# Query stores issued by ScalarE a step later, the next context loaded in a batch's fourth step, side work behind the context products

### What does this kernel compute?

```python
B, Lq, _ = q.shape                      # q = x: (8, 100, 128); k = v = context: (8, 1444, 128)
qh = (q @ W_qs).reshape(B, Lq, N_HEAD, K_DIM)
kh = (k @ W_ks).reshape(B, k.shape[1], N_HEAD, K_DIM)
vh = (v @ W_vs).reshape(B, v.shape[1], N_HEAD, V_DIM)
attn = jnp.einsum('bqhd,bkhd->bhqk', qh, kh) / temperature
attn = jax.nn.softmax(attn, axis=-1)
out = jnp.einsum('bhqk,bkhd->bqhd', attn, vh).reshape(B, Lq, N_HEAD * V_DIM)
out = out @ fc_w + fc_b
x = out + residual
mu = jnp.mean(x, axis=-1, keepdims=True)
var = jnp.mean(jnp.square(x - mu), axis=-1, keepdims=True)
return (x - mu) * jax.lax.rsqrt(var + LN_EPS) * ln_g + ln_b
```

### Which lines change?

ScalarE waits for a head's low half and issues its two stores, at the beginning of its side work in the step after the projection; SyncE no longer issues them. SyncE waits for the split context and loads the next one in step 3 of a batch, behind the reciprocals of step 2, instead of ahead of step 0. The last quarter of batch 1's queries is loaded in step 1 of that batch instead of step 0. TensorE runs side work after the step's context products. The order in which the banks of the ring are handed out turns by a fixed list.

```diff
+    TURN = [4, 2, 3, 0, 1]
     entries = [e for t in range(LATE_STEPS, TILES) for e in step_entries(0, t)]
+    ends = len(entries)
     for i, e in enumerate(entries):
-        first_bank[e] = (i - len(entries)) % RING
+        first_bank[e] = TURN[i % RING]
+    for kind in range(1, LAST + 1):
...
+            bank_of[kind][e] = TURN[(ends + i - len(entries)) % RING]
...
-            def store_queries(n):          # sp.wait_ge, sp.dma_start: as below, by SyncE
...
+            CTX_STEP = 3
             def body(b, kind):
-                if kind != LAST:
-                    sp.wait_ge(ctx_lo_done, b * CHUNKS + CHUNKS)
-                    sp.wait_ge(ctxT_ready, b * CHUNKS + CHUNKS)
-                    load_ctx(sp, b + 1)
                 for t in range(TILES):
+                    if t == CTX_STEP and kind != LAST:
+                        sp.wait_ge(ctx_lo_done, b * CHUNKS + CHUNKS)
+                        sp.wait_ge(ctxT_ready, b * CHUNKS + CHUNKS)
+                        load_ctx(sp, b + 1)
                     if t == GROUPS[group_of(t)].stop - 1:
                         spread_reciprocals(b, group_of(t), kind == 0)
-                    for what, n in sides(kind, t):
-                        if what == "Q":
-                            store_queries(n)
-                    if (kind, t) == (1, 0):
+                    if (kind, t) == (1, 1):
                         load_queries(b, QBLOCKS - 1, 1)
...
+                    if ahead:
+                        context_product(t)
                     for what, n in sides(kind, t):
                         side(t, what, n)
-                    if ahead:
-                        context_product(t)
...
+            def store_queries(n):
+                i, h = set_of(n)
+                act.wait_ge(q_lo_done, QBLOCKS + n + 1)
+                for store, part in zip((q_store_hi, q_store_lo), stage_of(n)):
+                    act.dma_start(store[SETS[i].start - 1:SETS[i].stop - 1, :, Q * h:Q * h + Q].rearrange("b p q -> p b q"),
+                                 part.rearrange("p (b q) -> p b q", q=Q).bitcast(F32))\
+                      .then_inc(q_stored[i][h % STAGES[i]], 16)
+
             def side(b, t, kind):
+                before = sides(kind, t - 1) if t else sides(kind - 1, TILES - 1) if kind == 1 else []
+                for what, n in before:
+                    if what == "Q":
+                        store_queries(n)
```

More of the change, by code:

```diff
@@ L128, in step_entries @@
         return scores + [(what, t, n) for what, n in sides(kind, t)]
[L131 to L137, removed]
     LAST_PROJ, LAST_PRODUCT = ("s", TILES, 0), ("s", TILES, 1)
@@ L154, in cross_attention @@
     plain = [e for e in early + list(LATE.values()) if e[0] not in ("s", "q", "ctxT", "X")]
+    bank_of = [{} for _ in range(LAST + 1)]
     first_bank = bank_of[0]
@@ L165, in cross_attention @@
         assert not sides(0, t)
+    TURN = [4, 2, 3, 0, 1]
     entries = [e for t in range(LATE_STEPS, TILES) for e in step_entries(0, t)]
+    ends = len(entries)
     for i, e in enumerate(entries):
-        first_bank[e] = (i - len(entries)) % RING
+        first_bank[e] = TURN[i % RING]
+    for kind in range(1, LAST + 1):
+        entries = [e for t in range(TILES) for e in step_entries(kind, t)]
+        if kind == LAST:
+            entries += [("s", TILES, c) for c in range(CHUNKS)]
+        for i, e in enumerate(entries):
+            bank_of[kind][e] = TURN[(ends + i - len(entries)) % RING]
     in_order = [list(banks) for banks in bank_of]
@@ L392, in spread_reciprocals @@
                   .then_inc(rows_spread, 16)
-            def store_queries(n):
[L396 to L401, removed]
             def load_queries(b, n, kind):
```

### What did one profiled run look like?

One profiled execution on the slowest core, in us unless ns is written; L12 is line 12 of the kernel. 1 busy time (PEld: TensorE's weight loads), 2 busy tenths in 40 slices (PEclk: granted clock), 3 DMA queues, 4 the chain that ended last, 5 costly groups with the idle time before them and its releaser, 6 DMA issues.

```text
span 694.6 us, 11689 instructions
## 1 busy us (share of the span) xinstructions
PE 639.1 (92%) x3860; PEld 567.9 (82%) x3860; DVE 486.4 (70%) x1057; ACT 438.4 (63%) x1129; POOL 74.0 (11%) x93
## 2 busy tenths in 40 slices
PE   7988887988999499994999999999999999999997
PEld 6867766778988498884988898888988898889896
DVE  2765666655887458874588778777778768876884
ACT  2656556545776357763477666776677767775782
POOL 5310000130002100012000120013000400021000
PEclk8989999998999799998899999999999999999999
DMA  5202243333231332303312021111111021200101
GB/s 168 76 13 63 73 89 78 92 94 83 60 82 41 93 82 60 83 17 93 83 36 57 20 81 36 37 39 45 41 39 49 14 80 35 59 16 12 13 12 40
DMA packets 53043, 39.66 MB, mean 57 GB/s; under 512 B 36284, under 2 KB 50312, under 8 KB 53000
## 3 DMA queue, kind: packets, MB, share of 16 engines
q1 hardware_dynamic: 52424, 37.80, 21.7%
q10 hardware_dynamic: 576, 1.30, 0.6%
HBM read 27.15 MB, written 11.93 MB: 56 GB/s over the span
## 4 chain that ended last, share of the span: by engine, by line
PE 77%; DVE 10%; ACT 3%; DMA 3%; issue 3%; POOL 1%; SPq 1%; DVEq 0%; ACTq 0%; POOLq 0%
PE tbank L648 15%; PE pv L714 9%; PE pv L716 8%; PE pv L715 8%; PE ring L524 8%; PE ring L525 7%; PE ring L526 7%; PE ring L725 4%; DVE wt_lo L990 4%; DVE mx L865 4%; DMA q_store_lo<-stage 2%; ACT wt_hi L835 2%; PE ring L532 2%; PE tbank L650 1%; DMA x_in<-in_x_dram 1%
## 5 line engine op out<-in xcount | busy, mean ns | idle before, releaser
L835 ACT ACTIVATE wt_hi<-tbank 128x512 fp32r<-128x512 f32 (+1 forms) x312 | 181.4, 582 | 197.0 <-PE tbank L648 139.2
L865 DVE TENSOR_REDUCE mx<-ring 128x1 f32<-128x512 f32 (+1 forms) x309 | 193.7, 652 | 109.0 <-PE ring L526 108.6
L990 DVE TENSOR_TENSOR wt_lo<-tbank,wt_hi 128x512 fp32r<-128x512 f32 (+3 forms) x312 | 189.3, 620 | 58.7 <-ACT wt_hi L835 58.7
L648 PE MATMUL tbank<-ident,weights 128*128 128x128 f32 (+1 forms) x1144 | 179.0, 274 | 27.5 <-DVE wt_lo L990 27.0
L753 ACT ACTIVATE weights<-ring,neg_max 128x512 f32<-128x512 f32 (+1 forms) x309 | 200.4, 660 | 0.3
L648 PEld LDWEIGHTS tbank<-ident,weights 128*128 128x128 f32 (+1 forms) x1144 | 137.9, 141 | 75.7 <-issue 40.0
L524 PE MATMUL ring<-ctxT_hi,q_hi 128*128 128x512 f32 (+2 forms) x309 | 136.5, 442 | 3.4 <-DVE xT_lo L881 3.4
L714 PE MATMUL pv<-wt_hi,ctx_hi 128*128 128x384 f32 (+1 forms) x341 | 125.0, 367 | 0.0
L525 PE MATMUL ring<-ctxT_lo,q_hi 128*128 128x512 f32 (+2 forms) x309 | 118.7, 384 | 0.0
L526 PE MATMUL ring<-ctxT_hi,q_lo 128*128 128x512 f32 (+2 forms) x309 | 118.2, 383 | 0.0
L715 PE MATMUL pv<-wt_hi,ctx_lo 128*128 128x384 f32 (+1 forms) x341 | 117.7, 345 | 0.0
(11 more groups left out here) (121 smaller groups left out, 492.4 us busy)
## 6 DMA issues: line engine op xcount, KB each, us to landing
q_hi<-q_store_hi SPq DMA_DIRECT2D x28, 200.0 KB, 3.7
q_lo<-q_store_lo SPq DMA_DIRECT2D x28, 200.0 KB, 3.9
ctx_in<-in_ctx_dram SPq DMA_DIRECT2D x7, 704.0 KB
recip_rows<-recip_line SPq DMA_DIRECT2D x24, 192.0 KB, 4.1
q_store_hi<-stage SPq DMA_DIRECT2D x16, 200.0 KB, 3.7
q_store_lo<-stage SPq DMA_DIRECT2D x16, 200.0 KB, 4.3
q_store_hi<-stage SPq DMA_DIRECT2D x16, 150.0 KB, 2.8
q_store_lo<-stage SPq DMA_DIRECT2D x16, 150.0 KB, 3.1
```

The costliest lines, as they stand in the source:

```text
L648: done = pe.transpose(dst[:, i, 0:r], weights[0:r, t % 2, keys_of(s)], ident[0:r, 0:r])
L835: act.activation(wt_hi[g % 2][:, CS * c:CS * c + CS, at:at + r], tbank[k % TBANKS][:, :, 0:r], ACT.Copy).then_inc(wt_hi_done, 1)
L865: dve.tensor_reduce(mx[:, t, c:c + 1], src[:, 0:WIDTH[c]], AX.X, ALU.max).then_inc(chunk_max, 1)
L990: done = dve.tensor_tensor(wt_lo[g % 2][:, part, at:at + r], tbank[k % TBANKS][:, 0:n, 0:r], wt_hi[g % 2][:, part, at:at + r].bitcast(F32) ...
```

### What were the times without the change?

| what | before |
|---|---|
| three runs | 696.66, 694.26, 696.11 us; median 696.11 us |
| profiled execution | 696.35 us, span 694.6 us, mean granted clock 0.969 |
| TensorE busy | 639.1 us (92%) |
| VectorE, ScalarE busy | 486.4 us (70%), 438.4 us (63%) |
| ScalarE idle until a query store had landed (before L774) | 30.1 us, 5 times |
| SyncE waiting at the load of the next context (L364) | 109.2 us, 6 times |
| chain that ended last | PE 77%, DVE 10%, ACT 3%, DMA 3%, issue 3% |

### Did it help?

The edit saved 6.6% of the run time.

The changed kernel took 649.63 us (median of four runs, 649.46 to 650.84), the kernel before beside it 696.38; the ratio is 0.9337, 95% interval 0.9312 to 0.9361. The profiled execution has a span of 647.7 us against 694.6.

A forecast was written before the change was run, and what follows sets the result against it. TensorE was taken to set the time from 375 us on and to wait before that. Long waits 25, clock 10 and bank waits 10 made 45 us; 696 less 45, with 3 given back, gave 654 us, range 640 to 669.

The forecast's parts named there:

- The long waits at the weight transposes: TensorE's waits before 375 us, 24.7 us in all, the longest 9.3; nearly all should go.
- The clock comes back: Beside three stalls the clock falls, as to 0.90 over 200 to 250 us, 5 us lost; an estimated 10 us returns.
- the three long stalls: TensorE's stalls while query stores wait behind SyncE's context load; the forecast put clock losses beside them, 10 us back in all.
- 10 of 12.4 us of bank waits: TensorE waits 12.4 us for PSUM banks of side work; VectorE gets some 3 us more to read out, 10 gained.
- ScalarE's 64 issues: Query stores on ScalarE, 0.51 us each, some 33 us; most fit behind exponentials, the first batch is tight, 3 us taken back.
- The later batches stay as they are: The batches after those with query copies and stores; no change in their time was forecast.
- The way to slower: ScalarE paces all steps with queries: 33 us of issues added, only 12.4 of bank waits gained, 717 us; slower 0.04.
- no store stands behind that wait: With stores on ScalarE and the load in the fourth step, SyncE's context wait delays no store; nearly all 24.7 us go.

### Why was the prediction right?

The forecast was 654 us (640 to 669), and 649.63 us was measured. The main cause of the gain: in batches 1 to 3 the query stores no longer stand in SyncE's program behind the wait for the next context. Those batches give back 31.2 of the 46.9 us between the profiled spans. The load in step 3 alone took the kernel from 695.67 to 665.46 us, and the stores on ScalarE alone to 665.7: each part undoes the same stall, so the two gains do not add. The rest comes mainly from side work placed behind the context products, in batch 0: alone, with the turned banks, it took the kernel to 676.95 us. The two causes sum to 695.67 - 665.46 = 30.2 and 695.67 - 676.95 = 18.7 us, 48.9 in all; both in one kernel, with the stores left on SyncE, gave 48.1 us (695.67 to 647.61), and the whole change 46.8.

The forecast added up 25 us of long waits, 10 of clock and 10 of bank waits, and took 3 back for ScalarE, 42 in all. Between the profiled spans TensorE's idle time in batches 1 to 3 gave 24.7 us, its busy time 9.8, and its idle time in the start and batch 0 12.4, 46.9 in all; a cost of ScalarE's issues is not established.

- *The long waits at the weight transposes go, 25 us.* Confirmed. Over batches 1 to 3 TensorE waited there 24.7 us before and 1.9 after; its idle time of all kinds in these batches fell from 26.7 to 2.0 us.
- *The clock comes back, 10 us, beside the three long stalls.* Right in kind; the sum is right by luck. TensorE's busy time fell by 9.8 us, but by 2.2, 2.0 and 2.3 us in batches 1 to 3, for nearly the same matmuls: 6.5 us. The other 3.3 us came back in the start and batch 0, for which nothing was counted. There the kernel before ran at a granted clock of 0.50 from 44 to 50 us, right behind a 3.4 us wait for the bank of the transposed x, and the changed kernel, which does not have that wait, at 1.00: some 6 us of work at half speed, 3 us lost (up to that wait the two kernels are within 0.1 us of each other). The step that failed is the reading of a mean clock as lost time, 5 us for each stall. In batch 3 the mean of 0.94 over 87.92 us would be 10.5 us at the lower level. In windows of 2 us the granted clock is 0.50 from 324 to 334 us, but TensorE stood still until 329.69 us, and the timeline of the kernel before shows how little work ran slowly (start us, us, instruction):

```profile
329.69 0.87 PE L648 MATMUL tbank<-ident,weights 128*128 128x128 f32 x3 [9.26 <-DVE wt_lo L990]
...
333.49 0.52 PE L714 MATMUL pv<-wt_hi,ctx_hi 128*128 128x384 f32 x1
333.81 0.46 PE L715 MATMUL pv<-wt_hi,ctx_lo 128*128 128x384 f32 x1
334.11 0.34 PE L716 MATMUL pv<-wt_lo,ctx_hi 128*128 128x384 f32 x1
334.28 0.34 PE L714 MATMUL pv<-wt_hi,ctx_hi 128*128 128x384 f32 x1
```

  Products start 0.32 us apart until about 333.8 us and 0.17 us apart from 334.1 us on: the two levels of the clock, 1.2 and 2.4 GHz. From 329.69 to 334.11 us are 4.4 us of work at the lower level, half of which, 2.2 us, is the loss; the rest of the low clock fell into the wait itself and cost nothing more. The Trainium skill, "TensorE: Matmul & The Clock Gate", Part 1, says that the array's default state is throttled and that activity releases the throttle; this trace agrees, with 4.4 us of work at half speed after 9.26 us of none.

- *Side work behind the products takes away 10 of 12.4 us of bank waits.* Confirmed, and a little small. From the start to the end of batch 0 the waits for banks fell from 17.3 to 0.5 us, but 3.3 us of waits at the weight transposes are new there, and TensorE's idle time fell by 12.4 us (22.3 to 9.9); with the 3.3 us of clock that stretch is 15.7 us shorter. The forecast, which read the waits from 60 us on, had left out 1.5 us of the same kind and the 3.4 us for which the first scores of step 3 waited for the bank of the transposed x. It is the turned order of banks that removes that last one: alone it took the kernel from 694.73 to 692.4 us, while side work moved without it gave 678.41 us with that wait still there.
- *ScalarE's 64 issues, 33 us in all, cost 3 us.* A cost is not established. The whole change with the stores left on SyncE took 647.61 us (ratio 0.9302, 0.9279 to 0.9324; whole change 0.9312 to 0.9361), and in the traces the start and batches 0 and 1 were 184.49 us long with SyncE's stores and 186.28 with ScalarE's; the intervals overlap. The 33 us were a little high, since only the low halves took 0.51 us and the high halves a median of 0.40 on SyncE; on ScalarE the medians were 0.53 and 0.38, 29 us in all. Most of it hides: ScalarE sat idle behind issues for 5.3 us, at six places. The timeline of the changed kernel in a step of batch 0 shows both (start us, us, instruction):

```profile
100.39 0.68 ACT L742 ACTIVATE weights<-ring,neg_max 128x512 f32<-128x512 f32 x1
100.68 0.38 ACTq L805 DMA_DIRECT2D q_store_hi<-stage  x1
...
101.05 0.61 ACT L742 ACTIVATE weights<-ring,neg_max 128x420 f32<-128x420 f32 x1
101.09 0.51 ACTq L805 DMA_DIRECT2D q_store_lo<-stage  x1
...
101.64 0.33 ACT L747 ACTIVATE weights<-ring,neg_max 128x72 f32<-128x72 f32 x1
101.64 0.52 ACTq L805 DMA_DIRECT2D q_store_hi<-stage  x1
102.19 0.54 ACTq L805 DMA_DIRECT2D q_store_lo<-stage  x1
102.84 0.42 ACT L763 ACTIVATE stage<-ring 128x300 fp32r<-128x300 f32 x1 [0.88 <-issue]
```

  The issues stand behind these exponentials in ScalarE's program, but the first pair goes out while they are still running (to 101.97 us); only the second pair leaves ScalarE idle, for 0.88 us.

- *The later batches stay as they are.* Confirmed: batch 4 took 74.13 us before and 74.15 after, with 73.6 us of TensorE's work in both.
- *The way to slower, ScalarE pacing all steps with queries and waiting for landings as before,* did not happen. In batches 2 and 3 TensorE is idle for 0.1 and 0.5 us, and ScalarE's idle time until a store had landed fell from 30.1 us to this (total us, times, longest):

```profile
ACT stage L763 <- DMA q_store_lo<-stage: 1.2, 2, 0.6
```

What the prediction did not see is that two of the three parts do the same work. Its sentence "no store stands behind that wait" is true of either: the stores on ScalarE alone gave 665.7 us, the load in step 3 alone 665.46.

It is the program order, and no second path to memory. The profile does list ScalarE's stores under another queue (q10 moved 1.30 MB before and 12.77 after), and the larger stores landed in a median of 3.7 (high half) and 4.3 us (low half) before and 2.5 and 3.7 us after. But these differences are far below the stalls of 6.0 to 9.3 us, and the stalls went just as well with every store on SyncE's queue and the context load moved. The Trainium skill, "DMA: Bandwidth & Descriptors", section "Issuing engines are not separate DMA queues", says that issuing from several engines saves only the time of initiating a transfer. This case agrees: beside the other two parts the kernel took 647.61 us with SyncE's stores and 649.63 with ScalarE's.

### What carries over to other kernels?

An issue stands behind every wait ahead of it in its engine's program, also a wait that it does not need. Before moving a late store to another engine, look which wait stands ahead of it, and move that one first: here five lines on one engine did what a new issuer did. A wait for a bank can be hidden by placing work with other operands ahead of it, without a faster engine: that alone, with the old order of banks, took this kernel from 694.73 to 678.41 us. Parts of a change that free the same resource should be priced as one, and the cost of a lowered clock by the work that ran at it, not by the mean over a stretch that holds the wait.

### What did the runs show of the hardware?

An issue of a transfer on ScalarE took 0.38 to 0.54 us in the step of batch 0 shown above, and the first pair ran beside exponentials that stand ahead of it in the program. Of some 29 us of issues by ScalarE only 5.3 us show as idle time of that engine. Its busy time, 438.4 us before and 440.0 after, says nothing of this, because the profile does not count issues as busy. So a free stretch of the engine was not needed for each issue here, only for those for which no earlier activation was left to run.
